# One-hot products for the last three token blocks, and three collecting planes in place of five

### What does this kernel compute?

```python
x = x + _L0_ffn_ref(_L0_cond_ref(x, cond_8, ...), ...)   # layer one: linear+LoRA, then top-2 of 8 experts per token
x = x + _L1_ffn_ref(_L1_cond_ref(x, cond_8, ...), ...)   # layer two
# end of layer one, per token: the two chosen experts' rows, weighted by their gates
sel = jnp.take_along_axis(y, top_idx[:, :, None], axis=1)
out = jnp.einsum('tkc,tk->tc', sel, top_w)
# layer two, first part: each of the 8 batches of 128 tokens has its own gated network
hidden = jax.nn.silu(up) * gate
out = jnp.einsum('bsh,bdh->bsd', hidden, wd) + bd[:, None, :]
# layer two, second part: each of 8 experts takes its k = 256 best tokens
S = jax.nn.sigmoid(xt @ Wg).T
G, I = jax.lax.top_k(S, k)
out = (jnp.einsum('ekf,efh->ekh', hid, W2) + b2[:, None, :]) * G[..., None]
new_x = jnp.zeros_like(xt).at[I.reshape(-1)].add(out.reshape(-1, h))
```

### What was edited?

Layer one's end: the last three blocks (13, 14, 15) are scattered on a semaphore of their own, and their rows for the tokens of batches 0 and 1 go to an unread half of `picked`. Those rows reach the sums of batches 0 and 1 as products with one-hot matrices that hold the gates (`late_1h`), so these two batches read `picked` after 13 scatters. Gates go through DRAM (`gates`) and are gathered behind scatters 3, 5 and 7. The `keep_warm` before layer two goes. Batches 0 and 1 pass layer two's first part up to `turn_d` ahead of the pipeline of batches 2 to 7, and their x1 is turned back from x1T for the final sum. The pieces of the other batches are all issued by SP, on two rows of `picked` each.

The end: three planes; experts 0 and 1 share plane 0, experts 2 and 3 plane 1, expert 4 has plane 2. The second expert of a plane is scattered with `compute_op=ALU.add`, after the first one has landed, and GpSimd's order is 0, 2, 1, 3, 4. VectorE adds three planes rather than five: plane 0 after expert 4's `score`, plane 1 after expert 6's, plane 2 last.

```diff
 SPREADS = 4
-PLANES = 5
+PLANES = 3
 DENSE = E - SPARSE
...
         rows1 = nc.dram_tensor("rows1", (T, ROW), F32).ap()
-        picked = nc.dram_tensor("picked", (K * T, C), F32).ap()
+        picked = nc.dram_tensor("picked", (2 * K * T, C), F32).ap()
+        gates = nc.dram_tensor("gates", (K * T, 1), F32).ap()
         plane = [nc.dram_tensor(f"plane{e}", (T, C), F32).ap() for e in range(PLANES)]
...
             load(c1_sb[:], c1, in_gw)
+            sp.wait_ge(y0_cleared, 2)
+            for k in range(K):
+                load(picked_of(k, 0, EARLY), no_rows, picked_cleared)
             sp.wait_ge(x_turned, 3)
...
                 load(v2_sb[:, e].rearrange("p f c -> p (f c)"), v2[:, e * NF * C:(e + 1) * NF * C], in_v)
+                if e == 2:
+                    sp.wait_ge(wt_ready, 1)
+                    load(gates.rearrange("(k p c) o -> p k (c o)", k=K, p=P), wt[:], gates_written)
             load(x_sb[:], x.rearrange("(c p) d -> p c d", p=P), in_x)
             load(c2b_sb[:].rearrange("p e c -> p (e c)"), rows[:, C2R:C2R + E * C].to_broadcast([P, E * C]), in_c2b)
-            sp.wait_ge(scattered, NB * 16)
+            sp.wait_ge(scattered, FIRST_LATE * 16)
+            for k in range(K):
+                load(got[:, k, 0:EARLY], picked_of(k, 0, EARLY), early_in)
+            sp.wait_ge(scattered_late, LATE * 16)
             for h, (c0, c1_) in enumerate(PIECES):
-                load(got[:, 0, c0:c1_], picked_of(0, c0, c1_), got_in[h])
-            sp.wait_ge(x1_ready, NC)
+                for k in range(K):
+                    load(got[:, k, c0:c1_], picked_of(k, c0, c1_), got_in[h])
+            sp.wait_ge(x1_ready, NC - EARLY)
             sp.wait_ge(zero_ready, 1)
...
-            for e in range(PLANES):
-                sp.wait_ge(added[e], 16 * min(NH, SCATTERS - NH * e))
+            for n, e in enumerate(PLANE_LAST):
+                sp.wait_ge(added[e], 16 * NH)
                 for g in range(2):
-                    load(part[e][:, 512 * g:512 * g + 512], plane_of(e, g), part_in[e] if g == 0 else rest_in[e])
+                    load(part[n][:, 512 * g:512 * g + 512], plane_of(n, g), part_in[n] if g == 0 else rest_in[n])
             for g, (c0, c1_) in enumerate(OUT_PIECES):
...
                 pool.wait_ge(y_kept, min(b + E, NPAIR))
-                pool.indirect_dma_start(out=picked, out_offset=rows_at(sidx, b), in_=y0[:, b],
-                                        in_offset=None).then_inc(scattered, 16)
+                if b < FIRST_LATE:
+                    pool.indirect_dma_start(out=picked, out_offset=rows_at(sidx, b), in_=y0[:, b],
+                                            in_offset=None).then_inc(scattered, 16)
+                else:
+                    pool.indirect_dma_start(out=picked, out_offset=rows_at(late_idx, b - FIRST_LATE), in_=y0[:, b],
+                                            in_offset=None).then_inc(scattered_late, 16)
+            def gather_gate(i):
+                pool.wait_ge(gates_written, 16)
+                pool.indirect_dma_start(out=late_gate[:, i:i + 1], out_offset=None, in_=gates,
+                                        in_offset=rows_at(sidx, FIRST_LATE + i)).then_inc(late_gates_in, 16)
             for b in range(1, NB):
                 gather(b)
             pool.wait_ge(sidx_ready, 1)
+            pool.wait_ge(picked_cleared, 16 * K)
+            pool.wait_ge(late_idx_ready, 1)
             for b in range(NB):
                 scatter(b)
+                if b in GATES_BEHIND:
+                    gather_gate(GATES_BEHIND.index(b))
             pool.wait_ge(got_in[0], 32)
...
-            def add(e):
-                for h in range(min(NH, SCATTERS - NH * e)):
+            def put_rows(e):
+                for h in range(NH):
                     pool.wait_ge(y1_kept, NH * e + h + 1)
                     i = e * NH + h
-                    pool.indirect_dma_start(out=plane[e], out_offset=rows_at(idx1, i), in_=y1[:, e % Y1_RING, h],
+                    pool.indirect_dma_start(out=plane[PLANE_OF[e]], out_offset=rows_at(idx1, i), in_=y1[:, e % Y1_RING, h],
                                             in_offset=None).then_inc(added[e], 16)
+            def add_rows(e):
+                pool.wait_ge(added[e - 1], 16 * NH)
+                for h in range(NH):
+                    pool.wait_ge(y1_kept, NH * e + h + 1)
+                    i = e * NH + h
+                    pool.indirect_dma_start(out=plane[PLANE_OF[e]], out_offset=rows_at(idx1, i), in_=y1[:, e % Y1_RING, h],
+                                            in_offset=None, compute_op=ALU.add).then_inc(added[e], 16)
...
             pool.wait_ge(zeroed, 16 * PLANES)
-            for e in range(PLANES):
-                add(e)
-                if e + GATHERS_AHEAD < SPARSE:
-                    gather1(e + GATHERS_AHEAD)
+            for e in ADD_ORDER:
+                if PLANE_OF.index(PLANE_OF[e]) == e:
+                    put_rows(e)
+                else:
+                    add_rows(e)
...
+            def late_rows(b, i):
+                pe.wait_ge(y_kept, min(FIRST_LATE + i + E, NPAIR))
+                return pe.matmul(bank[b][:, 0:P], y0[:, FIRST_LATE + i], late_1h[:, i, P * b:P * b + P],
+                                 start=False, stop=(i == LATE - 1))
             pe.wait_ge(in_x, 16)
-            for b in range(TURNED_SUMS):
+            pe.wait_ge(late_1h_ready, 1)
+            for b in range(EARLY):
                 pe.matmul(bank[b][:, 0:P], x_sb[:, b], ident, start=True, stop=False)
-            keep_warm(bank[4], 24)
+                for i in range(LATE - 1):
+                    late_rows(b, i)
             pe.wait_ge(in_cw, 16 * NC)
+            def sum_early(b):
+                pe.wait_ge(gate_diag_ready, 1)
+                pe.wait_ge(early_in, 32)
+                for k in range(K):
+                    pe.matmul(bank[b][:, 0:P], got[:, k, b], gate_diag[:, b, k], start=False, stop=False)
+                late_rows(b, LATE - 1).then_inc(x1_turned, 1)
+            def turn_back():
+                for b in range(EARLY):
+                    mm = pe.transpose(bank[6][:, P * b:P * b + P], x1T[:, b], ident)
+                mm.then_inc(x1_back, 1)
             def turn_x1(b):
-                if b < TURNED_SUMS:
-                    pe.wait_ge(gate_diag_ready, 1)
-                    pe.wait_ge(got_in[b], 32)
-                    for k in range(K):
-                        mm = pe.matmul(bank[b][:, 0:P], got[:, k, b], gate_diag[:, b, k], start=False, stop=(k == K - 1))
-                    mm.then_inc(x1_turned, 1)
-                    return
-                pe.wait_ge(x1_ready, b + 1)
-                pe.wait_ge(x1T_ready, b - 1 if b == TURNED_SUMS else b)
+                pe.wait_ge(x1_ready, b + 1 - EARLY)
+                pe.wait_ge(x1T_ready, b - 1 if b == EARLY else b)
                 pe.transpose(bank[0][:, 0:P], x1[:, b], ident).then_inc(x1_turned, 1)
...
             pe.wait_ge(in_v, 16 * 2 * E)
-            for b in range(NC + 3):
-                if b < NC and b != TURNED_SUMS:
+            sum_early(0)
+            sum_early(1)
+            up_gate(0)
+            up_gate(1)
+            turn_back()
+            down1(0)
+            down1(1)
+            turn_d(0)
+            turn_d(1)
+            for b in range(EARLY, NC + 3):
+                if b < NC:
                     turn_x1(b)
-                if 0 <= b - 1 < NC:
+                if EARLY <= b - 1 < NC:
                     up_gate(b - 1)
-                if b == TURNED_SUMS:
-                    turn_x1(b)
                 if b > NC:
                     up1(0, 0, (b - NC - 1,))
-                if 0 <= b - 3 < NC:
+                if EARLY <= b - 3:
                     turn_d(b - 3)
-                if 0 <= b - 2 < NC:
+                if EARLY <= b - 2 < NC:
                     down1(b - 2)
...
-            act.wait_ge(scattered, NB * 16)
-            for h, (c0, c1_) in enumerate(PIECES):
-                act.dma_start(got[:, 1, c0:c1_], picked_of(1, c0, c1_)).then_inc(got_in[h], 16)
             def take_x1(b):
                 act.wait_ge(x1_turned, b + 1)
                 if b >= 2:
                     act.wait_ge(upgate, b - 1)
-                act.activation(x1T[:, b % 2], bank[b if b < TURNED_SUMS else 0][:, 0:P], ACT.Copy).then_inc(x1T_ready, 1)
+                act.activation(x1T[:, b % 2], bank[b if b < EARLY else 0][:, 0:P], ACT.Copy).then_inc(x1T_ready, 1)
...
-            for b in range(NC + 3):
+            take_x1(0)
+            take_x1(1)
+            silu(0)
+            silu(1)
+            act.wait_ge(x1_back, 1)
+            act.activation(x1[:, 0:EARLY].rearrange("p c d -> p (c d)"), bank[6][:, 0:EARLY * P], ACT.Copy).then_inc(x1_copied, 1)
+            take_d(0)
+            take_d(1)
+            squash(0)
+            take_row(0)
+            squash(1)
+            take_row(1)
+            for b in range(EARLY, NC + 3):
                 if b < NC:
```

(113 more changed lines are left out.)

### What did one profiled run look like?

One profiled execution on the slowest core, in us unless ns is written; L12 is line 12 of the kernel. 1 busy time (PEld: TensorE's weight loads), 2 busy tenths in 40 slices (PEclk: granted clock), 3 DMA queues, 4 the chain that ended last, 5 costly groups with the idle time before them and its releaser, 6 DMA issues.

```text
span 148.4 us, 3688 instructions
## 1 busy us (share of the span) xinstructions
PE 138.6 (93%) x1148; PEld 123.0 (83%) x1148; DVE 94.2 (63%) x313; ACT 84.2 (57%) x257; POOL 62.7 (42%) x72
## 2 busy tenths in 40 slices
PE   7999887999999999999999999999989999999960
PEld 3766787999999999984889977778978999999960
DVE  5567946555566555444499786777244497467883
ACT  0687916877777666630267878985336255557400
POOL 5320277555577555552500000002677787775000
PEclk9999999999999999999999999999999999999999
DMA  4999612999999992111801960031022212457704
GB/s 138 346 419 326 213 40 77 309 346 374 400 390 376 270 360 75 35 40 48 266 7 46 402 262 3 0 155 18 19 59 61 59 38 60 157 186 242 262 25 141
DMA packets 12997, 26.16 MB, mean 176 GB/s; under 512 B 2098, under 2 KB 5554, under 8 KB 12594
## 3 DMA queue, kind: packets, MB, share of 16 engines
q1 hardware_dynamic: 10336, 21.53, 41.7%
q0 software_dynamic: 1792, 3.73, 8.2%
q10 hardware_dynamic: 850, 0.66, 1.3%
HBM read 19.98 MB, written 5.93 MB: 175 GB/s over the span
## 4 chain that ended last, share of the span: by engine, by line
PE 64%; DMA 12%; DVE 12%; issue 3%; POOL 3%; ACT 2%; ACTq 1%; SPq 1%; DVEq 0%; POOLq 0%
PE bank L631 13%; PE bank L621 13%; PE bank L713 6%; PE bank L838 5%; PE bank L820 4%; DMA w_sb<-plane 4%; DMA plane<-x_sb,idx 3%; PE bank L585 3%; DMA got<-picked 3%; PE bank L680 2%; PE bank L689 2%; POOL plane L487 2%; DMA xg<-rows,idx 2%; PE bank L512 2%; PE bank L790 2%
## 5 line engine op out<-in xcount | busy, mean ns | idle before, releaser
L974 ACT ACTIVATE hT<-bank,w_now 128x128 f32<-128x128 f32 x88 | 25.1, 368 | 11.5 <-PE bank L621 11.5
L1054 ACT ACTIVATE h1T<-bank,c_sb 128x256 f32<-128x256 f32 x44 | 18.3, 471 | 13.9 <-PE bank L713 13.8
L631 PE MATMUL bank<-w_sb,hT 128*128 (+1 forms) x184 | 24.5, 276 | 0.3 <-ACT hT L974 0.3
L621 PE MATMUL bank<-xg,w_now 128*128 (+1 forms) x176 | 23.4, 276 | 0.8 <-ACT xg L958 0.8
L458 POOL DMA_INDIRECT xs<-rows,gidx x15 | 15.1, 1009 | 18.6 <-DVE gidx L1203 9.1
L631 PEld LDWEIGHTS bank<-w_sb,hT 128*128 128x128 f32 x184 | 22.4, 192 | 0.5 <-ACT hT L974 0.5
L621 PEld LDWEIGHTS bank<-xg,w_now 128*128 128x128 f32 x176 | 21.4, 192 | 1.0 <-issue 1.0
L463 POOL DMA_INDIRECT picked<-y,sidx x16 | 15.5, 970 | 10.1 <-DVE y L1250 8.6
L480 POOL DMA_INDIRECT xg<-rows,idx x14 | 14.6, 1044 | 7.2 <-DVE idx L1379 3.5
L713 PE MATMUL bank<-xgT,v_sb 128*128 128x256 f32 x56 | 14.2, 384 | 0.1
L1250 DVE SCALAR_TENSOR_TENSOR y<-bank,pairm,y 128x128 f32 (+1 forms) x23 | 8.1, 350 | 9.7 <-PE bank L631 9.5
(11 more groups left out here) (214 smaller groups left out, 249.0 us busy)
## 6 DMA issues: line engine op xcount, KB each, us to landing
v_sb<-in_v SPq DMA_DIRECT2D x16, 256.0 KB
cw_sb<-in_cond_w SPq DMA_DIRECT2D x8, 386.5 KB, 7.2
plane<-y SPq DMA_DIRECT2D x5, 512.0 KB, 5.5
w_sb<-plane SPq DMA_DIRECT2D x10, 256.0 KB, 3.2
w_sb<-in_w SPq DMA_DIRECT2D x2, 1024.0 KB, 7.2
w_sb<-in_w SPq DMA_DIRECT2D x1, 1290.0 KB, 7.1
w_sb<-in_w SPq DMA_DIRECT2D x1, 774.0 KB, 5.4
rows<-row SPq DMA_DIRECT2D x1, 544.0 KB, 2.8
```

Of the source, the lines that this page charges most:

```text
L621: mm = pe.matmul(bank[2 + j % 2][:, P * f:P * f + P], w1_of[:, P * f:P * f + P], xsT[:, bass.ds((j - e) * P, P)], start=True, stop=True)
L631: mm = pe.matmul(bank[6 + j % 2][:, 0:C], hT[:, j % 2, P * f:P * f + P], w2_sb[:, bass.ds(e * (NF * C) + f * C, C)], start=(f == 0), stop= ...
L974: ins = act.activation(hT[:, j % 2, P * f:P * f + P], bank[2 + j % 2][:, P * f:P * f + P], ACT.Relu, bias=w1_of[:, F + f:F + f + 1])
L1054: act.activation(h1T[:, n % 2, fc], bank[UP_BANKS[(2 * n + h) % 4]][:, CAP * f:CAP * f + CAP], ACT.Gelu, bias=c1_sb[:, e * NF + fc:e * NF ...
```

### How long did it take before?

| | |
|---|---|
| median of three runs | 150.72 us (149.67 to 152.1) |
| the profiled execution's own time | 150.33 us |
| its span | 148.4 us |
| TensorE busy | 138.6 us (93%) |
| VectorE busy | 94.2 us (63%) |
| ScalarE busy | 84.2 us (57%) |
| GpSimd busy | 62.7 us (42%) |
| chain that ended last | PE 64%, DMA 12%, DVE 12%, issue 3%, POOL 3%, ACT 2% |

### What was predicted before the run?

The prediction took the seam of the two layers to be bound by a round trip through DRAM. It summed -2.1 us there and +2.3 us at the end to about +0.2 us: 150.9 us, range 148.2 to 153.3 us.

### Did it help?

Slower: a run takes 1.2% more time than it did.

| | before | after |
|---|---|---|
| median of ten runs | 150.84 us (149.67 to 152.59) | 152.79 us (151.24 to 158.5) |
| the profiled execution's own time | 150.33 us | 151.25 us |
| its span | 148.4 us | 149.4 us |
| TensorE / VectorE busy | 138.6 / 94.2 us | 136.9 / 91.3 us |
| GpSimd busy | 62.7 us | 68.9 us |

The changed kernel is slower: the ratio of after to before is 1.0115, with a 95% interval of 1.0066 to 1.0163, about 1.7 us. TensorE and VectorE do less work and GpSimd 6.2 us more.

A forecast was written before the change was run, and what follows sets the result against it.

The forecast's parts named there:

- -2.1 us at the seam: Between the two layers: with two batches' later products already done, the batch pipeline ends about 2.1 us earlier.
- +2.3 us at the end: At the kernel's end: plane 0's add delays expert 5's score and the one-hot products by 2 to 3 us, likeliest 2.3.
- +0.2 us, no change that would show: Whole kernel: seam gain and end loss nearly cancel, 150.9 us; chance 0.75 of staying within 2%.
- the place of `take_part(0)`: VectorE near the end: plane 0's add, 1.34 us plus one expert's delay, stands ahead of expert 5's score.
- more if an adding scatter lands more slowly than a plain one: At the end: delay above the 2 to 3 us if adding scatters land more slowly; no size given.
- batch 2's `up_gate` near 74.5 us: At the seam: batch 2 needs the last scatter and ScalarE first finishes batches 0 and 1; starts 1.5 us earlier.
- near 68 us: At the seam, TensorE: `up_gate` of batches 0 and 1 starts near 68 us; it started at 72.62 us before.
- batches 0 and 1 wait only for the last kept rows: At the seam: early read-back leaves the DRAM round trip, so these batches wait only for VectorE's last kept rows.
- Plane reads and adds that were taken away: At the end: two plane reads and their adds go, but those adds mostly fill VectorE's waiting; no gain counted.
- The strongest way to the other side: VectorE's plane 0 wait fits idle time, whole seam gain stays, batch 2 starts earlier: 147.5 us; over 2% faster: chance 0.13.

### Why the time came out this way, and where the prediction failed

**The main cause of the outcome is the adding transfers at the end.** Four of the ten scatters became `compute_op=ALU.add`. With those four made plain (which leaves out the sum of two experts' rows) and all else of the change left in place, the kernel went from 1.0115 to 0.9924 of the time before; with nothing but those four made adding in the old kernel, it went to 1.0127. Each holds GpSimd 1.58 us instead of 0.97, and lands 3.6 us after its issue instead of 2.3. GpSimd issues the scatters one behind another, with 0.3 us between them, so four times 0.6 us is 2.4 us on the way to the last plane. Counted from expert 4's down products, SP had issued its last plane read after 10.7 us with adding scatters and after 8.35 us with plain ones (139.90 less 129.19, and 138.21 less 129.86): the same 2.4 us.

**The sum.** The prediction said -2.1 us at the seam, +2.3 us at the end, 150.9 us. With the end alone changed the kernel measured 1.0153 (1.0102 to 1.0203), which is +2.3 us (1.5 to 3.1). With the seam alone changed it measured 0.9887 (0.9809 to 0.9965), which is -1.7 us (-2.9 to -0.5). The whole change measured +1.7 us (1.0 to 2.5). The prediction's "+0.2 us, no change that would show" missed that loss, although the measured time lies inside its range of 148.2 to 153.3 us. The two parts measured alone add up to only +0.6 us. Their intervals allow the +1.7 us of the whole, but the rest is not explained. By the middle values the end came out at the size that was forecast, so the miss of 1.5 us lies at the seam or in what the two parts do to each other.

**The step that failed: the cause of the loss at the end.** The prediction derived its 2.3 us from the place of `take_part(0)`, VectorE's add of plane 0, ahead of expert 5's score, and gave adding scatters only "more if an adding scatter lands more slowly than a plain one". The size was met by luck, as the mechanism was only a part of it. The wait was there: VectorE idled 4.64 us ahead of that add, TensorE 2.40 us behind it, and the one-hot products began 10.95 us after the start of expert 4's down products on TensorE instead of 7.95. But with that add moved behind the scores of experts 5 and 6 they began after 7.95 us again, and the stretch from those down products to the end of the span was 20.2 us as before the move, against 18.4 us in the old kernel; the last plane's read, late by the same adding scatters, ended the kernel instead. And with plain scatters the add could stay where it was, with a wait of 2.88 us: the one-hot products began after 8.9 us, and the stretch was 18.2 us. By these traces about 1.0 of the 3.0 us that the one-hot products lost goes with the new place and order, 2.0 with the adding transfers, and the 1.0 us by itself did not lengthen the stretch.

Two limits lay almost on top of each other, and both were late by the same four transfers: in the changed kernel VectorE waited only 0.34 us between its add of the last plane and the one-hot products. The trace of the kernel before already showed the second one. Its chain that ended last runs through a scatter on GpSimd, its landing and the read of the last plane, and not through the one-hot products:

```profile
132.79 4.01 DMA plane<-x_sb,idx
...
137.66 5.42 DMA w_sb<-plane
...
143.17 0.70 DVE c_tok L1467
```

The prediction left this path out of its sum. The kernel before has no adding scatter, so it had no duration for one either.

**The seam, mis-sized.** The prediction put batch 2's `up_gate` near 74.5 us, because ScalarE would first finish batches 0 and 1. It came at 75.62 us, 0.3 us earlier than before instead of 1.5. The reason it gave held in part: TensorE, too, turned batch 2 only at 74.69 us, behind the last products of batch 1. And all of it came later, as TensorE needed from 66.48 to 69.46 us for x, the one-hot products and the gated sums before the first `up_gate`, where the prediction had it near 68 us. At expert 4's down products the lead was 0.8 us instead of 2.1. One trace is a coarse measure of it: four executions with the changed seam reached that point at 129.19 to 130.72 us, three with the old one at 129.97 to 131.09, on the average 0.5 us later. In two of the four TensorE stood waiting for the early read-back, 1.6 and 0.7 us, where the prediction had batches 0 and 1 wait only for the last kept rows; so a part of the seam's gain hangs on when that read lands. By the timed runs 2.1 us is not excluded.

**Plane reads and adds that were taken away.** The prediction gave these no value. With plain scatters the stretch to the end was 18.2 us on three planes and 18.4 us on five, but that does not show that they are worth nothing. With three planes VectorE began to add the last one 12.1 us after the start of expert 4's down products instead of 13.2, while the one-hot products came 1.0 us later and ended the kernel.

**The strongest way to the other side**, that VectorE's wait would fit into idle time (147.5 us), did not come. With plain scatters it nearly would have: TensorE then waited 0.36 us for expert 5's score instead of 2.40.

**What stays open.** Whether the longer issue or the later landing weighs more was not separated; both come with the same transfer. Plain scatters together with the moved add were not tried. With the add moved and the scatters adding, the kernel took 1.0065 (1.0014 to 1.0116) of the time before, against 1.0115 for the whole change; the stretch in the trace did not shrink, but the timed runs do not exclude that the move gives a part back.

### What carries over to other kernels?

An accumulating scatter is not a scatter with a free add: price it by its own issue time and its own landing time, above all where one engine issues all of them in a row. Before two transfers are merged to save reads and adds on another engine, see whether that engine waits for them anyway; here VectorE had the room and GpSimd's queue had not. When a stall is removed and the end does not move, follow the chain again: a second limit set by the same cause may lie just behind the first.

### What did the runs show of the hardware that was not expected?

An indirect scatter of 128 rows of 512 bytes with an add in the transfer made many more packets than one without. The profile page's count (packets, MB, share of the time) for the software queue in the kernel before:

```profile
q0 software_dynamic: 1792, 3.73, 8.2%
```

and in the kernel before with four adding scatters:

```profile
q0 software_dynamic: 2240, 3.73, 9.3%
```

The bytes are the same, and four adding scatters bring 448 packets more, 112 for each. With 56 indirect transfers in the kernel before, a plain one has 32 packets on the average, and so an adding one 144, which is more than one for each row.

The Trainium skill, "DMA: Bandwidth & Descriptors", section "Anatomy of one DMA — SWDGE (gpsimd) path", fits a transfer's time as 2.0 us and its bytes over 436 GB/s; for these 64 KB that is an estimate of 2.15 us. The four scatters that were made plain come near it, with a median of 2.3 us to landing; the ten plain ones of the kernel before had a median of 2.9 us and a longest of 4.0. The adding ones differ, with 3.6 us for the same bytes; there the measurement decides.

The kernel lets the second expert's scatter wait until the first one's has landed. The Trainium skill's "DMA: Bandwidth & Descriptors", section "Rules for kernel authors", asks for that wait, as an accumulating transfer reads its destination first and writes it later. In the trace this wait was free, by 0.30 us of idle time ahead of the first adding scatter, the same as ahead of the plain ones: the order 0, 2, 1, 3, 4 had put another expert's scatters in between.
